# Gated mixer blocks in two buffer sets and two bank pairs, with a new order of the steps

## The edit

Both sets get the views that the gated mixer needs (`GatedViews`), and block k uses set k % 2 and one of two bank pairs (`gated_banks`). A gated block then waits for the result of the block two before it, and `pre` 0 and 1 wait for gated blocks 2 and 3. The state passes from one set to the other by a copy ahead of the first state step of the next block (`SA`), in place of a copy inside the set. The one start per pass becomes a start and a pace per pass (`PASSES`), so the order of all steps is a new one, for the other passes too. In the rest of the diff, names such as `z` or `G0` become `g.z` or `A`.

```diff
-        class DeltaSet:
+        class GatedViews:
+
+            def __init__(self, b, s):
+                a1, a2, a3 = (part(b.R1, i) for i in range(3))
+                a5, a6, a7 = (part(b.R2, i) for i in range(3))
+                a8, a9 = (part(b.R3, i) for i in range(2))
+                self.xn, self.xT, self.qs = b.vB, b.vT[:, VHALO:VHALO + N], b.xTn
+                self.z = self.zl = self.ks = a1
+                self.ez = self.lnf = self.Ei = self.qi = a2
+                self.thq = self.H = a3
+                self.DT = self.Et = self.ki = a5
+                self.g1T = a5[0:AD, :]
+                self.D8 = self.E8q = self.q8 = a6
+                self.E8k = self.k8 = a7
+                self.D16 = self.E16 = self.qk16 = a8
+                self.D32 = self.E32 = self.qk32 = a9
+                self.og, self.osq, self.oT = block(a6), block(a7), a8
+                self.KV = b.R4[:, :].rearrange("p (c t d) -> p c t d", c=4, d=AD)
+                self.AT = b.R5[:, :].rearrange("p (h t d) -> p h t d", h=AH, d=P)
+                self.sg, self.va = (block(part(b.R6, i)) for i in range(2))
+                self.kt = block(b.R7[:, :])
+                self.SA = b.R8[:, :].rearrange("p (n d) -> p n d", d=AD)
+                self.Fd = sb(f"Fd_{s}", [P, NC])
...
+        sets = [BlockSet(i) for i in range(2)]
+
+        gn = Norm("gla", [s.gated.xn for s in sets])
...
         def pre_banks(k):
 
-            return (G0, G1_) if k else (D1, D2)
+            return (D1, D2) if k == 0 else (G0, G1_)
+
+        def gated_banks(k):
+
+            return (G0, G1_) if k % 2 else (D1, D2)
...
-        PRE = [176, 344, 434, 524]
-        STARTS = {
-            "fold": [4],
-            "gated": [0, 82, 167, 252],
-            "route": [83.5, 166, 251, 336, 356, 514, 604, 694],
-            "expert": [115, 195, 280, 364, 418, 541, 631, 721],
-            "pre": PRE,
-            "taps": PRE,
-            "fir": PRE,
-            "scan": [265, 433, 523, 613],
+
+        PASSES = {
+            "fold": [(4, 1)],
+            "gated": [(9.35, 1.004), (46.92, 1.143), (95.06, 1.105), (141.04, 1.127)],
+            "route": [(92.87, 1.12), (157.35, 1.079), (228.34, 1.335), (306.91, 0.998),
+                     (390.78, 1.154), (658.19, 1.225), (917.56, 1.222), (1030.34, 0.258)],
+            "expert": [(129.53, 1.037), (188.35, 0.978), (271.32, 0.86), (339.15, 1.124),
+                      (581.16, 1.07), (849.83, 1.038), (964.68, 1.886), (1064.41, 2.786)],
+            "pre": [(228.91, 1.156), (337.69, 0.983), (585.11, 1.066), (842.34, 1.095)],
+            "taps": [(278.03, 0.707), (481.53, 1.118), (645.03, 0.39), (921.72, 0.346)],
+            "fir": [(248.34, 0.623), (338.17, 1.013), (612.82, 0.762), (840.83, 1.205)],
+            "scan": [(331.2, 0.727), (582.69, 1.014), (829.73, 0.995), (939.96, 1.165)],
         }
 
         order = []
-        for name, begins in STARTS.items():
-            for k, start in enumerate(begins):
+        for name, passes in PASSES.items():
+            for k, (start, pace) in enumerate(passes):
                 for i, off in enumerate(STEP_AT[name]):
-                    order.append((start + off, name, k, i))
+                    order.append((start + pace * off, name, k, i))
...
                 s, last = sets[k % 2], sets[1 - k % 2]
                 A, B = pre_banks(k)
                 yield
-                if k == 1:
-                    act.wait_ge(a_res, at(a_res, NB - 1, 1))
-                elif k:
+                if k < 2:
+                    act.wait_ge(a_res, at(a_res, NB - 2 + k, 1))
...
             def gated(k):
+                g = sets[k % 2].gated
+                A, B = gated_banks(k)
                 yield
                 pe.wait_ge(gn.xn_ready, at(gn.xn_ready, k, 1))
-                turn_tiles(G0, gn.xn, a_xT)
+                if k >= 2:
+                    pe.wait_ge(a_res, at(a_res, k - 2, 1))
+                turn_tiles(A, g.xn, a_xT)
                 yield
                 if k == 0:
                     pe.wait_ge(l_a, 16 * 8)
-                else:
-                    pe.wait_ge(a_res, at(a_res, k - 1, 1))
                 pe.wait_ge(a_xTs, at(a_xTs, k, 1))
-                pe.matmul(G1_[:, :], Wq[:, :], xTg[:, :], start=True, stop=True).then_inc(a_proj, 1)
...
                 A, B = pre_banks(k)
                 yield
                 pe.wait_ge(dn.xn_ready, at(dn.xn_ready, k, 1))
-                if k == 1:
-                    pe.wait_ge(a_res, at(a_res, NB - 1, 1))
-                elif k:
+                if k < 2:
+                    pe.wait_ge(a_res, at(a_res, NB - 2 + k, 1))
...
+                    if n == 0 and k:
+                        step(dve.tensor_copy(g.SA[:, 0, :], sets[1 - k % 2].gated.SA[:, NC, :]))
+                        settle()
...
-                                            sg[:, :, f], ALU.mult)
+                    ins = dve.tensor_tensor(g.og[:, :, f], (A, B)[hd][:, 0:NT * AD].rearrange("p (t d) -> p t d", d=AD),
+                                            g.sg[:, :, f], ALU.mult)
                 ins.then_inc(a_og, 1)
-                step(dve.tensor_copy(SA[:, 0, :], SA[:, NC, :]))
...
                 if k >= 2:
                     dve.wait_ge(b_ds, at(b_ds, k - 2, 1))
-                elif k:
-                    dve.wait_ge(a_res, at(a_res, NB - 1, 1))
+                else:
+                    dve.wait_ge(a_res, at(a_res, NB - 2 + k, 1))
```

More of the change, by code:

```diff
@@ L119, in __init__ @@
                 self.var, self.rstd = sb(f"var_{s}", [P, NT]), sb(f"rstd_{s}", [P, NT])
-                self.xn = xn if xn is not None else sb(f"xn_{s}", [P, NT, P])
+                self.xns = xn if xn is not None else [sb(f"xn_{s}", [P, NT, P])]
+                self.xn = self.xns[0]
                 self.var_ready, self.rstd_ready, self.xn_ready = signals(
@@ L159, in __init__ @@
                 self.og, self.osq, self.oT = self.m1, block(part(self.R4, 1)), part(self.R3, 1)
+                self.gated = GatedViews(self, s)
         def part(r, i):
@@ L678, in gated @@
             def gated(k):
+                g = sets[k % 2].gated
+                A, B = gated_banks(k)
                 yield
                 act.wait_ge(a_xT, at(a_xT, k, 1))
-                act.copy(xTg[:, :], G0[:, :]).then_inc(a_xTs, 1)
+                act.copy(g.xT[:, :], A[:, :]).then_inc(a_xTs, 1)
                 yield
                 act.wait_ge(a_proj, at(a_proj, k, 1))
-                act.activation(thq[:, :], G1_[:, :], ACT.Tanh, scale=0.5).then_inc(a_th, 1)
+                act.activation(g.thq[:, :], B[:, :], ACT.Tanh, scale=0.5).then_inc(a_th, 1)
                 yield
                 act.wait_ge(a_proj, at(a_proj, k, 3))
-                act.copy(flat(va), G0[:, :]).then_inc(a_vg, 1)
+                act.copy(flat(g.va), A[:, :]).then_inc(a_vg, 1)
                 act.wait_ge(a_proj, at(a_proj, k, 4))
-                act.copy(g1T, G1_[0:AD, :]).then_inc(a_vg, 1)
+                act.copy(g.g1T, B[0:AD, :]).then_inc(a_vg, 1)
                 yield
                 act.wait_ge(a_gate, at(a_gate, k, 1))
-                act.activation(flat(sg), G0[:, :], ACT.Tanh, scale=0.5).then_inc(a_th, 1)
+                act.activation(flat(g.sg), A[:, :], ACT.Tanh, scale=0.5).then_inc(a_th, 1)
                 yield
@@ L719, in gated @@
                 act.wait_ge(a_kiT, at(a_kiT, k, 1))
-                act.copy(flat(kt), G0[:, :]).then_inc(a_kts, 1)
+                act.copy(flat(g.kt), A[:, :]).then_inc(a_kts, 1)
                 yield
-                for i, bk in enumerate((G1_, G0)):
+                for i, bk in enumerate((B, A)):
                     act.wait_ge(a_KV, at(a_KV, k, 3 + i))
-                    act.copy(KV[:, 2 * i:2 * i + 2, :, :].rearrange("p c t d -> p (c t d)"), bk[:, :]).then_inc(a_KVs, 1)
+                    act.copy(g.KV[:, 2 * i:2 * i + 2, :, :].rearrange("p c t d -> p (c t d)"), bk[:, :]).then_inc(a_KVs, 1)
                 yield
@@ L987, in gated @@
                     pe.wait_ge(l_a, 16 * 8)
-                else:
-                    pe.wait_ge(a_res, at(a_res, k - 1, 1))
                 pe.wait_ge(a_xTs, at(a_xTs, k, 1))
-                pe.matmul(G1_[:, :], Wq[:, :], xTg[:, :], start=True, stop=True).then_inc(a_proj, 1)
-                pe.matmul(G0[:, :], Wk[:, :], xTg[:, :], start=True, stop=True).then_inc(a_proj, 1)
+                pe.matmul(B[:, :], Wq[:, :], g.xT[:, :], start=True, stop=True).then_inc(a_proj, 1)
+                pe.matmul(A[:, :], Wk[:, :], g.xT[:, :], start=True, stop=True).then_inc(a_proj, 1)
                 yield
@@ L995, in gated @@
                 for t in range(NT):
-                    mm = pe.matmul(tile(G0, t), tile(xTg, t), Wv[:, :], start=True, stop=True)
+                    mm = pe.matmul(tile(A, t), tile(g.xT, t), Wv[:, :], start=True, stop=True)
                 mm.then_inc(a_proj, 1)
                 pe.wait_ge(a_zq, at(a_zq, k, 2))
```

(78 more changed lines are left out.)

43 lines of the change are left out of this document (23 added, 20 removed).

## What the kernel has to compute

```python
x = L0_attn_a_x
x = x + _L0_attn_a_ref(_layernorm(x), ...)   # gated: S = S * exp(g_t) + k_t v_t ; o_t = q_t S
x = x + _L0_ffn_ref(_layernorm(x), ...)      # top-2 experts, gelu MLP
x = x + _L0_attn_b_ref(_layernorm(x), ...)   # delta rule in chunks of 32, short and long FIR, mixing
x = x + _L0_ffn_ref(_layernorm(x), ...)
```

```python
def step(S, inp):
    q_t, k_t, v_t, g_t = inp
    S = S * jnp.exp(g_t)[..., None] + k_t[..., None] * v_t[..., None, :]
    o_t = jnp.einsum('bhk,bhkv->bhv', q_t, S)
    return (S, o_t)
```

## Baseline

| what | before |
|---|---|
| median of 3 runs | 1098.35 us (1090.54 to 1100.17) |
| the profiled execution's own time | 1085.27 us |
| its span | 1083.5 us |
| TensorE busy | 678.2 us (63%) |
| VectorE busy | 464.2 us (43%) |
| ScalarE busy | 341.0 us (31%) |
| GpSimd busy | 325.9 us (30%) |

### One profiled run, no edit

How to read it: one execution, slowest core, us unless ns; L and a number is a source line. 1 busy time by engine, 2 the same in 40 slices (tenths; PEclk the granted TensorE clock), 3 DMA queues, 4 the chain that set the end, 5 groups by cost and what they waited for, 6 DMA issues and landing times. The chain is left out here.

```text
span 1083.5 us, 17489 instructions
## 1 busy us (share of the span) xinstructions
PE 678.2 (63%) x6842; PEld 541.5 (50%) x6842; DVE 464.2 (43%) x1475; ACT 341.0 (31%) x783; POOL 325.9 (30%) x291
## 2 busy tenths in 40 slices
PE   2466594667747699455765898237888057972372
PEld 1353583457635477343664765234667045761262
DVE  2445433542855523353353323954245664232310
ACT  1313331343433222311463433331245230340041
POOL 4002103303384100431356107453033742004202
PEclk9555696777766589767886995665998565995597
DMA  8400411220010310104114100001310003211231
GB/s 224 126 1 12 134 38 37 72 74 19 21 38 15 113 38 11 47 19 115 42 38 135 47 28 21 10 2 40 88 38 31 27 12 99 65 38 29 78 95 56
DMA packets 95361, 58.83 MB, mean 54 GB/s; under 512 B 8384, under 2 KB 92720, under 8 KB 95280
## 3 DMA queue, kind: packets, MB, share of 16 engines
q1 hardware_dynamic: 87024, 47.23, 14.9%
q0 software_dynamic: 4096, 8.40, 2.7%
q10 hardware_dynamic: 4160, 2.10, 0.8%
HBM read 37.39 MB, written 20.32 MB: 53 GB/s over the span
## 5 line engine op out<-in xcount | busy, mean ns | idle before, releaser
L596 POOL TENSOR_TENSOR R<-R 128x512 f32<-128x512 f32 x88 | 117.0, 1330 | 131.9 <-ACT R L821 125.6
L664 ACT ACTIVATE h<-bank,b1c 128x128 f32<-128x128 f32 x256 | 73.1, 368 | 151.5 <-PE bank L963 151.4
L567 POOL DMA_INDIRECT got<-slot_outs,slot x64 | 64.3, 1004 | 142.3 <-issue 142.0
L963 PE MATMUL bank<-xsT,W 128*128 128x128 f32 x512 | 87.9, 325 | 20.8 <-DVE xsT L1412 17.7
L1412 DVE COPY xsT<-bank 128x512 f32<-128x512 f32 (+1 forms) x48 | 32.1, 668 | 156.1 <-PE bank L950 156.0
L963 PEld LDWEIGHTS bank<-xsT,W 128*128 128x128 f32 x512 | 77.2, 230 | 30.0 <-DVE xsT L1412 22.1
L553 POOL DMA_INDIRECT slot_rows<-xn_moe,slot x64 | 62.9, 983 | 89.1 <-DVE slot L1368 72.1
L895 PE MATMUL bank<-ident,R 128*128 128x128 f32 x112 | 25.6, 372 | 101.1 <-DVE R L1721 73.2
L973 PE MATMUL bank<-W,h 128*128 128x128 f32 x512 | 84.2, 304 | 0.0
L973 PEld LDWEIGHTS bank<-W,h 128*128 128x128 f32 x512 | 72.7, 211 | 4.8 <-issue 1.8
L950 PE MATMUL bank<-ident,xs 128*128 128x128 f32 x184 | 36.0, 327 | 58.2 <-ACT h L664 38.0
(11 more groups left out here) (293 smaller groups left out, 1432.3 us busy)
## 6 DMA issues: line engine op xcount, KB each, us to landing
WD<-in_L_ffn_W SPq DMA_DIRECT2D x112, 128.0 KB
xs<-slot_rows SPq DMA_DIRECT2D x40, 256.0 KB, 3.0
slot_outs<-os SPq DMA_DIRECT2D x40, 256.0 KB, 2.3
slot_rows<-zeros SPq DMA_DIRECT2D x2, 1472.0 KB, 14.2
W<-in_L_ffn_W ACTq DMA_DIRECT2D x4, 512.0 KB, 10.9
W<-in_L_ffn_W SPq DMA_DIRECT2D x1, 2048.0 KB, 9.5
xs<-slot_rows SPq DMA_DIRECT2D x8, 192.0 KB, 2.5
slot_outs<-os SPq DMA_DIRECT2D x8, 192.0 KB, 2.0
```

The lines of the kernel that those rows point to most:

```text
L567: pool.indirect_dma_start(got[:, i, :], None, os_dram[m % 2][:, :], bass.IndirectOffsetOnAxis(slot[:, m % 2, i:i + 1], 0)).then_inc(d_got, 16)
L596: pool.tensor_tensor(dst, dst, s.tap[:, j % 2, :], ALU.add).then_inc(p_tap, 1)
L664: ins = act.activation(h[:, p % 2, i % 2, j, :], tile(F0, i % 2 * HH + j), ACT.Gelu, bias=b1t[:, j:j + 1])
L963: mm = pe.matmul(tile(F0, i % 2 * HH + j), W1t[:, j * P:(j + 1) * P], xsT[:, i // TG % 2, i % TG, :], start=True, stop=True)
```

## A guess before measuring

Bound: how many independent chains are in work in a stretch. Gated part to 260 us, `pre` 0 to 380, `pre` 1 beside `scan` 0 to 510 against 606, the rest unchanged: gain about 95 of 1098, so 1003 us, 950 to 1060.

## Timing with the edit

The changed kernel takes 987.44 us in the median (981.25 to 996.91, 4 runs) against 1094.44 us (1087.59 to 1100.17, 4 runs). By the profiled executions the span goes from 1083.5 to 982.3 us, 101 us less.

The account below looks back on a forecast made before the run.

Parts of the forecast that it names:

- the order stays about as it was: From the start of `pre` 2 on: order about unchanged, so the gain stays at about 95 us of 1098.
- The terms ahead of it: Up to `pre` 2: gated blocks end near 260 us, next point 380, then 510, where 606 stood before.
- Four gated blocks and two expert passes: Gated part: about 192 us of TensorE work at 70 to 75% busy, ending near 260 us.
- a thin start: Start of the gated part: little work at first, named within the estimate of 260 us, without its own size.
- The stretch from the last gated result to `pre` 1: `pre` 0 with one expert pass: 140 us less some 20 under the last gated block, to 380 us.
- `pre` 1 beside `scan` 0: After 380 us: takes 130.00 us, as `pre` 2 beside `scan` 1 did before, ending at 510 us.
- The pairing behind the gated blocks: Behind the gated part: `pre` 1 runs beside `scan` 0, bringing that point to 510 us instead of 606.
- The danger that the forecast named: Gated part: each block still costs some 100 us, four end near 380, about 1125 us total; slower by over 1% 0.07.

## Review

### Why the forecast was right in direction, close in size by luck, and wrong in its parts

The forecast was 1003 us against 987.44 measured, a gain of 95 against 107. It put all of that ahead of the third `pre` pass and nothing behind it. Neither half of that is what happened: by the traces 74 us come ahead of that pass and 27 behind it.

**The main cause.** Two gated neighbours in work at once give 56 us by the medians (58 by the spans), the largest single part of the gain: with the same two sets, but gated blocks one behind the other and the other passes moved back behind them in the new order, the kernel took 1044.11 us, and 1042.99 us on the old single set. Without overlap the last gated result comes at 344.9 us and TensorE is busy 61% of the gated stretch; with overlap it comes at 277.5 and the share is 75%. The second buffer set by itself is worth nothing measurable (1042.99 against 1044.11).

**The second cause.** The remaining 50 us or so are the new order of all the other passes: on the old buffers, with no overlap, it took the kernel from 1092.56 to 1042.99 us. Most of them lie in the second half, from the third `pre` to the end: on the old buffers, with the old first half and the new second half, the kernel took 1053.82 us, 40 us less by the medians, and that half took 449 us in the trace instead of 479. The changed kernel with the old second half took 1033.14 us.

**The step that failed** is the claim that from the third `pre` on "the order stays about as it was", and so the time too. The diff replaces the start of every pass and gives each a pace, and the forecast read the new list only for which pass stands beside which. That is indeed unchanged in the second half. What changed is where steps stand inside a pass. `pre` 3, for one, starts twelve units behind `scan` 2 instead of one, so matmuls of it and of an expert pass stand ahead of TensorE's wait at the scan's serial tail of softmax, mixing and norm. TensorE was idle at that wait for 21.45 us before and 7.20 us after; with `pre` 3, its taps and FIR and the expert pass beside it put back alone, it was 21.44 us, and the kernel took 999.69 us, 12 more (the intervals of the two just overlap). Part of that is paid back: in the changed kernel `pre` 3 is less far along, and TensorE waits 16.84 us for it right behind the tail, instead of 1.66. The half measured 452 us instead of 479, where the forecast had no difference. TensorE's idle time in it fell from 187 to 150 us, and that group put back alone brings it to 168, so the group accounts for about half of that fall; where the rest comes from stays open.

**The terms ahead of it were too favourable.** Four gated blocks and two expert passes were put at 260 us, from 192 us of TensorE work at 70 to 75%; they end at 277.5, with 184.30 us of work. The share is right only from the first gated result on (75%). Over the whole 278 us it is 66%: the forecast named a thin start, but its 260 us are 192 at 74% with nothing left for one. And the start became longer: the first gated result comes at 94.05 us instead of 81.36. Its norm now starts at 19.08 us instead of 9.47, behind a step of the weight folding in VectorE's line; with the blocks one behind the other it starts as late (19.27) and the result comes at 84.73, so some 3 of the 13 us go with the late norm and some 9 with the neighbour in work beside it. The stretch from the last gated result to `pre` 1 was put at 120 us and takes 113. `pre` 1 beside `scan` 0 was put at 130, as `pre` 2 beside `scan` 1 in the kernel before, and takes 140. So `pre` 2 begins at 530 instead of 510, and the gain up to there is 74 us instead of 95. This error and the 27 us that were left out nearly cancel, so that the total came out close is luck.

**The pairing behind the gated blocks was a needed step.** When `pre` 1 was moved behind `scan` 0 with the gated overlap left as it was, the kernel took 1026.77 us, 39 more. So much of the 67 us by which the gated blocks end earlier is lost when the passes behind them have no partner.

**The danger that the forecast named did not come.** It was that, with three chains in one fixed order, each gated block would still cost some 100 us, for about 1125 us in all. The gated results stand at 94.05, 157.19, 224.85 and 277.53 us, 53 to 68 us apart; they were 87 to 145 us apart before.

The Trainium skill, "Trainium Architecture — The Big Picture", section "Inside one NeuronCore", says that every engine runs its own instruction stream and meets the others only at semaphores. The trace agrees: in the kernel before, at the tail of the third scan, TensorE waited 21.45 us for VectorE's result with matmuls of `pre` 3 right behind that wait in its own line. The Trainium skill, "Perfetto Trace Analysis", section "Optimization Strategy", says of kernels with changing regimes that "performance may be improved by interleaving those regimes". The trace agrees: in the first gated block of the kernel before, alone, VectorE is busy 9.70 of the 10 us from 37 to 47 and TensorE 1.05, then TensorE 12.08 of the next 16 us and VectorE 3.08; and TensorE is busy 61% of the gated stretch without the overlap of two such blocks and 75% with it.

### What to carry to other kernels

Where long chains run on engines that work in sequence, doubling buffers only allows an overlap; the order of issue has to use it, and a run with the new buffers and the old kind of order tells the two apart. When a diff also changes the order of passes that it does not speak of, cost that as a change of its own: look at where an engine waits at a serial tail, and at what now stands in its line ahead of that wait. An estimate whose total is right can rest on two errors, so compare it with the trace point by point.

### What the runs showed of the hardware

TensorE's granted clock is not settled by the order of work alone. Up to the last gated result, the run of the changed kernel with the old order from `pre` 2 on has the same steps as the changed kernel. It had a mean granted clock of 0.70 there, the changed kernel 0.76 to 0.77, and the run with `pre` 1 moved behind `scan` 0, again with the same steps up to there, 0.77; each is a mean of stretches at 1.2 and at 2.4 GHz. In the run at 0.70 TensorE was busy for 194.56 us, against 46.20 + 138.10 = 184.30 us, yet that run reached the last gated result only 6 us later (283.5 against 277.5). So 10 us more of busy time went with 6 us more of time. The order with the gated blocks one behind the other is 67 us later at that point, with TensorE busy for 39.16 + 159.48 = 198.64 us, 14 more than in the changed kernel, so the clock can be no more than a small part of the 67 (an estimate from these busy times). Its row from the first to the last gated result shows 0.69, at a busy share of 61%. The Trainium skill, "TensorE: Matmul & The Clock Gate", section "Part 1: The HAM clock gate (the "warmup" mystery)", says that the gate passes half or all of the clock according to how busy TensorE has been. Here 0.69 at 61% and 0.77 at 75% go that way; 0.70 and 0.77 for the same steps do not follow from the order of work, and what sets them apart is not shown.
